# Masked attention over a dense graph: scores of two row tiles by seven block products in place of eight

### What is the reference?

```python
# x: 4096 x 256, adj: 4096 x 4096, W_Q, W_K, W_V: 256 x 256, all float32
h = jnp.maximum(_layernorm(x, axis=-1), 0.0)
HQ = h @ W_Q
HK = h @ W_K
scores = jnp.einsum('nd,md->nm', HQ, HK) * adj / sqrt(256)
x = x + softmax(scores, axis=1) @ (h @ W_V)
```

### What was edited?

Tiles 0 to 3 are done as before. Tiles 4 to 31 are done in 14 pairs (256 rows). For a pair and 1024 columns, the scores are a 2 by 2 block product (two row tiles, two halves of the depth, two chunks of 512 columns): eight block products of three matmuls each. The new code forms it by the Winograd form of Strassen's method with seven block products. Per pair, GpSimd forms four sums and differences of the blocks of `g` and splits all seven operands into high and low parts; once, in the first stage, it forms the four sums of key blocks for each 1024 columns (`t_hi`, `t_lo`; 16 operations of 512 columns for each of the four blocks).

The products share partial sums. ScalarE copies the first product from bank A into bank B and later bank B into bank D (`seed_b`, `seed_d`), so that further products are added onto them in PSUM, and it copies product 5 to SBUF (`keep_p5`); VectorE adds it to two of the four results. The adjacency multiplication is now done by chunks of 512 columns, in four functions `finish_*`, each tied to its own wait. The adjacency is loaded by quarters of a tile. `parts` has two buffers in place of four; its room is used for the new arrays. `g` is computed for two tiles at once. After the last score product, TensorE has the weighing of the end of tile 29 and of tiles 30 and 31 left.

```diff
+M_TOP = 4.0
...
-        parts = sb("parts", [P, PAIRS, 2, PAIR], F16)
+        parts = sb("parts", [P, 2, 2, PAIR], F16)
...
+        gf = sb("gf", [P, PRODUCTS, P])
+        ga = sb("ga", [P, 2, 2, PRODUCTS, P], F16)
+        p5 = sb("p5", [P, 2, BANK])
+        b22 = sb("b22", [P, BANK])
...
+        t_hi = sb("t_hi", [P, PAIRS, DC, PAIR], F16)
+        t_lo = sb("t_lo", [P, PAIRS, DC, PAIR], F16)
...
+        bank_a = ps_s[:, 0, 0:BANK]
+        bank_b = (ps_s[:, 0, BANK:PAIR], ps_s[:, 1, 0:BANK])
+        bank_d = ps_s[:, 1, BANK:PAIR]
+        bank_e = ps_g[:, 0, :]
...
+            for t in range(2):
+                for q in range(PAIRS):
+                    transpose_pair(0, t, q)
+                    load_adj(0, t + ABUFS, q)
+            store_tile(0, 0)
+            def tile(i, j, ahead):
+                for q in range(PAIRS):
+                    transpose_pair(i, j, q)
+                    if ahead:
+                        load_adj(i, j + ABUFS, q)
+                    if q == 1:
+                        load_residual(i, j)
+                store_tile(i, j - 1)
...
+            def whole(dst, c, d, half):
+                cols = slice((2 * c + half) * BANK, (2 * c + half + 1) * BANK)
+                nc.gpsimd.tensor_tensor(dst, ht_hi[:, d, cols], ht_lo[:, d, cols], ALU.add).then_inc(t_step, 1)
+            def less(dst, a, b):
+                nc.gpsimd.tensor_tensor(dst, a, b, ALU.subtract).then_inc(t_step, 1)
+            def high(c, d, half, src):
+                nc.gpsimd.tensor_copy(t_hi[:, c, d, half * BANK:(half + 1) * BANK], src).then_inc(t_step, 1)
+            def low(c, d, half, src):
+                cols = slice(half * BANK, (half + 1) * BANK)
+                return nc.gpsimd.tensor_tensor(t_lo[:, c, d, cols], src, t_hi[:, c, d, cols], ALU.subtract)
+            r1 = p5[:, 0, :]
+            r2 = p5[:, 1, :]
+            r3 = b22[:, :]
+            for c in range(PAIRS):
+                step = 15 * c
+                pool.wait_ge(ht_lo_done, 2 * c + 2)
+                if c == PAIRS - 1:
+                    pool.wait_ge(v_lo_done, GROUPS)
+                if c > 0:
+                    pool.wait_ge(t_built, c)
+                whole(r1, c, 0, 1)
+                whole(r2, c, 0, 0)
+                whole(r3, c, 1, 1)
+                pool.wait_ge(t_step, step + 2)
+                less(r2, r1, r2)
...
+                low(c, 1, 0, r2).then_inc(t_built, 1)
+            for n in range((TILES - FIRST) // 2):
+                step = 5 * n
+                pool.wait_ge(gf_ready, n + 1)
+                nc.gpsimd.tensor_tensor(gf[:, S1], gf[:, S3], gf[:, A22], ALU.add).then_inc(combined, 1)
+                pool.wait_ge(combined, step + 1)
+                nc.gpsimd.tensor_tensor(gf[:, S2], gf[:, S1], gf[:, A11], ALU.subtract).then_inc(combined, 1)
+                nc.gpsimd.tensor_tensor(gf[:, S3], gf[:, A11], gf[:, S3], ALU.subtract).then_inc(combined, 1)
+                pool.wait_ge(combined, step + 2)
+                nc.gpsimd.tensor_tensor(gf[:, S4], gf[:, A12], gf[:, S2], ALU.subtract).then_inc(combined, 1)
+                pool.wait_ge(combined, step + 4)
+                nc.gpsimd.tensor_copy(ga[:, n % 2, 0], gf[:]).then_inc(combined, 1)
+                pool.wait_ge(combined, step + 5)
+                nc.gpsimd.tensor_tensor(ga[:, n % 2, 1], gf[:], ga[:, n % 2, 0], ALU.subtract).then_inc(ga_ready, 1)
...
+            def product(dst, n, operand, hi, lo, fresh):
+                nc.tensor.matmul(dst, ga[:, n % 2, 0, operand, :], hi, start=fresh, stop=False,
+                                 skip_group_check=True)
+                nc.tensor.matmul(dst, ga[:, n % 2, 0, operand, :], lo, start=False, stop=False,
+                                 skip_group_check=True)
+                return nc.tensor.matmul(dst, ga[:, n % 2, 1, operand, :], hi, start=False, stop=True,
+                                        skip_group_check=True)
+            def keys(b, d, half):
+                cols = slice((2 * b + half) * BANK, (2 * b + half + 1) * BANK)
+                return ht_hi[:, d, cols], ht_lo[:, d, cols]
+            def sums(b, d, half):
+                cols = slice(half * BANK, (half + 1) * BANK)
+                return t_hi[:, b, d, cols], t_lo[:, b, d, cols]
+            def products_1_5(i, n, b):
+                first = isinstance(i, int) and 2 * i + n == 0
+                if b == 0:
+                    pe.wait_ge(ga_ready, lin(i, 2, n + 1))
+                if first and b == 0:
+                    pe.wait_ge(scaled, PAIRS * FIRST - 1)
+                else:
+                    pe.wait_ge(c11_scaled, block_count(i, n, b))
+                product(bank_a, n, A11, *keys(b, 0, 0), True).then_inc(p1_full, 1)
+                if first:
+                    pe.wait_ge(t_built, b + 1)
+                if not (first and b == 0):
+                    pe.wait_ge(p5_kept, block_count(i, n, b))
+                product(bank_e, n, S1, *sums(b, 0, 0), True).then_inc(p5_full, 1)
+            def products_2_6(i, n, b):
+                pe.wait_ge(b_seeded, block_count(i, n, b + 1))
+                product(bank_a, n, A12, *keys(b, 1, 0), False).then_inc(c11_full, 1)
+                product(bank_b[b % 2], n, S2, *sums(b, 1, 1), False).then_inc(u2_full, 1)
+            def products_3_7(i, n, b):
+                pe.wait_ge(d_seeded, block_count(i, n, b + 1))
+                product(bank_b[b % 2], n, S4, *keys(b, 1, 1), False).then_inc(c12_full, 1)
+                product(bank_d, n, S3, *sums(b, 0, 1), False).then_inc(u3_full, 1)
+            def product_4(i, n, b):
+                pe.wait_ge(c22_added, block_count(i, n, b + 1))
+                product(bank_d, n, A22, *sums(b, 1, 0), False).then_inc(c21_full, 1)
...
+            def turn(i, v, more):
+                j = 2 + 2 * v
+                products_1_5(i, v, 1)
+                weigh_values(i, j - 1, 6)
+                products_3_7(i, v, 0)
+                weigh_values(i, j - 1, 7)
+                products_2_6(i, v, 1)
+                weigh_values(i, j, 0)
+                product_4(i, v, 0)
+                weigh_values(i, j, 1)
+                products_1_5(i, v, 2)
+                weigh_values(i, j, 2)
+                products_3_7(i, v, 1)
+                if more:
+                    g_pair(i, v + 1)
+                weigh_values(i, j, 3)
+                products_2_6(i, v, 2)
+                weigh_values(i, j, 4)
+                product_4(i, v, 1)
+                weigh_values(i, j, 5)
...
             def high_parts(i, j, q):
-                if not (isinstance(i, int) and UNROLL * i + j == 0):
-                    act.wait_ge(turned[q], lin(i, 16 * UNROLL, 16 * j))
+                if q >= 2:
+                    act.wait_ge(turned[q - 2], lin(i, 16 * UNROLL, 16 * (j + 1)))
+                elif not (isinstance(i, int) and UNROLL * i + j == 0):
+                    act.wait_ge(turned[q + 2], lin(i, 16 * UNROLL, 16 * j))
                 act.wait_ge(exp_done, lin(i, UNROLL * PAIRS, PAIRS * j + q + 1))
-                nc.scalar.copy(parts[:, q, 0, :], prob[:, j % ABUFS, q * PAIR:(q + 1) * PAIR]
+                nc.scalar.copy(parts[:, q % 2, 0, :], prob[:, j % ABUFS, q * PAIR:(q + 1) * PAIR]
                                ).then_inc(high_done, 1)
...
+            def copy_g_pair(i, n):
+                act.wait_ge(gp_full, lin(i, 2, n + 1))
+                if not (isinstance(i, int) and 2 * i + n == 0):
+                    act.wait_ge(ga_ready, lin(i, 2, n))
+                nc.scalar.copy(gf[:, 0:4].rearrange("p k n -> p (k n)"), ps_g[:, 1, :]).then_inc(gf_ready, 1)
+            def seed_b(i, n, b):
+                act.wait_ge(p1_full, block_count(i, n, b + 1))
+                if isinstance(i, int) and 2 * i + n == 0 and b < 2:
+                    act.wait_ge(scaled, PAIRS * FIRST - 1 + b)
+                else:
+                    act.wait_ge(c12_scaled, block_count(i, n, b - 1))
+                nc.scalar.copy(bank_b[b % 2], bank_a).then_inc(b_seeded, 1)
+            def keep_p5(i, n, b):
+                act.wait_ge(p5_full, block_count(i, n, b + 1))
+                if isinstance(i, int) and 2 * i + n == 0 and b < 2:
+                    act.wait_ge(t_built, PAIRS)
+                else:
+                    act.wait_ge(c22_scaled, block_count(i, n, b - 1))
+                nc.scalar.copy(p5[:, b % 2, :], bank_e).then_inc(p5_kept, 1)
+            def seed_d(i, n, b):
+                act.wait_ge(u2_full, block_count(i, n, b + 1))
+                if isinstance(i, int) and 2 * i + n == 0 and b == 0:
+                    act.wait_ge(scaled, PAIRS * FIRST)
+                else:
+                    act.wait_ge(c21_scaled, block_count(i, n, b))
+                nc.scalar.copy(bank_d, bank_b[b % 2]).then_inc(d_seeded, 1)
...
+            def turn(i, v, more):
+                j = 2 + 2 * v
+                seed_b(i, v, 1)
+                keep_p5(i, v, 1)
+                exp_pair(i, j, 2)
```

(148 more changed lines are left out.)

295 lines of the change are left out of this document (212 added, 83 removed).

### Where does the old version spend its time?

The page is one execution under the profiler, slowest core; times in us unless marked ns, Lnnn a source line. Parts: engine busy times, 40 slices in busy tenths (PEclk is TensorE's granted clock), DMA queues, the critical chain, the costliest instruction groups (busy, mean ns, idle before and its releaser), DMA issues.

```text
span 745.6 us, 11541 instructions
## 1 busy us (share of the span) xinstructions
PE 723.2 (97%) x4240; PEld 403.2 (54%) x4240; DVE 407.5 (55%) x700; ACT 351.7 (47%) x511; POOL 1.4 (0%) x9
## 2 busy tenths in 40 slices
PE   3899999999999999999999999999999999999996
PEld 2675555555555555555555555555555555555553
DVE  5776555546555455555455545555555465555543
ACT  4677554333555533345554333455543335555342
POOL 0000000000000000000000000000000000000000
PEclk9999999999999999999999999999999999999999
DMA  9616989888888788887988787888877788885457
GB/s 314 238 69 170 241 202 214 208 171 213 219 224 221 208 210 189 184 219 209 234 209 208 201 187 196 220 213 231 212 211 191 177 209 220 223 222 116 83 118 125
DMA packets 285120, 147.82 MB, mean 198 GB/s; under 512 B 267952, under 2 KB 281008, under 8 KB 281008
## 3 DMA queue, kind: packets, MB, share of 16 engines
q1 hardware_dynamic: 284560, 147.09, 78.9%
q10 hardware_dynamic: 544, 0.52, 0.3%
HBM read 76.28 MB, written 4.19 MB: 108 GB/s over the span
## 4 chain that ended last, share of the span: by engine, by line
PE 91%; DVE 4%; ACT 3%; DMA 2%; issue 0%; DVEq 0%; ACTq 0%
PE ps_s L324 43%; PE ps_o L340 29%; PE ps_o L342 15%; PE ps_g L306 3%; PE ps_o L296 1%; DVE v_hl L538 1%; DMA parts_t<-parts 1%; DVE ht_lo L531 1%; DMA prob<-in_x_dram 1%; DVE bn L511 1%; ACT prob L400 1%; ACT prob L472 1%; ACT ht_hi L412 1%; PE ps_s L269 1%; DVE prob L564 0%; ACT parts L480 0%
## 5 line engine op out<-in xcount | busy, mean ns | idle before, releaser
L340 PE MATMUL ps_o<-v_hl,parts_t 128*128 128x512 f16 x1024 | 346.0, 379 | 2.5 <-DMA parts_t<-parts 2.5
L342 PE MATMUL ps_o<-v_hl,parts_t 128*128 128x256 f16 x1024 | 279.1, 273 | 0.0
L570 DVE TENSOR_TENSOR parts<-prob,parts 128x1024 f16<-128x1024 f32 x128 | 156.8, 1225 | 158.3 <-ACT parts L480 158.3
L564 DVE CUSTOM_DVE_ANT_0 prob<-ps_s,prob,p_max 128x1024 f32<-128x1024 f32 x96 | 123.0, 1282 | 145.5 <-PE ps_s L324 145.5
L324 PE MATMUL ps_s<-ht_hi,g_hi 128*128 128x512 f16 x512 | 194.1, 379 | 1.1 <-DVE ht_lo L531 1.1
L324 PE MATMUL ps_s<-ht_lo,g_hi 128*128 128x512 f16 x512 | 194.0, 379 | 0.0
L324 PE MATMUL ps_s<-ht_hi,g_lo 128*128 128x512 f16 x512 | 194.0, 379 | 0.0
L466 ACT ACTIVATE exp_bias<-p_max,neg_exp_scale 128x1 f32<-128x1 f32 x32 | 9.4, 294 | 347.1 <-DVE p_max L564 347.1
L340 PEld LDWEIGHTS ps_o<-v_hl,parts_t 128*128 128x128 f16 x1024 | 100.2, 98 | 120.4 <-DMA parts_t<-parts 3.3
L472 ACT ACTIVATE prob<-prob,exp_bias,exp_scale 128x1024 f32<-128x1024 f32 x128 | 158.7, 1240 | 1.1
L480 ACT CAST parts<-prob 128x1024 f16<-128x1024 f32 x128 | 133.8, 1045 | 6.2
(11 more groups left out here) (71 smaller groups left out, 275.0 us busy)
## 6 DMA issues: line engine op xcount, KB each, us to landing
prob<-in_adj_dram SPq DMA_DIRECT2D x32, 2048.0 KB, 7.9
prob<-in_x_dram SPq DMA_DIRECT2D x8, 512.0 KB, 11.0
x_out<-in_x_dram SPq DMA_DIRECT2D x32, 128.0 KB, 2.1
out_dram<-x_out SPq DMA_DIRECT2D x32, 128.0 KB, 2.4
parts_t<-parts SPq DMA_TRANSPOSE x128, 4.5
w_in<-in_L_gnn_W_Q_dram ACTq DMA_DIRECT2D x1, 256.0 KB, 5.1
w_in<-in_L_gnn_W_V_dram SPq DMA_DIRECT2D x1, 256.0 KB, 5.9
w_in<-in_L_gnn_W_K_dram ACTq DMA_DIRECT2D x1, 256.0 KB, 6.4
```

What stands on the lines that cost most here:

```text
L340: nc.tensor.matmul(ps_o[:, j % 2, :], parts_t[:, q, 0, col, :], v_hl[:, m, :], start=(m == 0), stop=False)
L342: last = nc.tensor.matmul(ps_o[:, j % 2, 0:D], parts_t[:, q, 1, col, :], v_hl[:, m, 0:D], start=False, stop=(m == TILES - 1))
L564: nc.vector.tensor_tensor_reduce(out=v, in0=ps_s[:, q % 2, :], in1=v, scale=1.0, scalar=start, op0=ALU.mult, op1=ALU.max, accum_out=p_max[ ...
L570: nc.vector.tensor_tensor(parts[:, q, 1, :], prob[:, j % ABUFS, q * PAIR:(q + 1) * PAIR], parts[:, q, 0, :], ALU.subtract).then_inc(low_do ...
```

### How fast was the old version?

| what | value |
|---|---|
| median of three runs | 746.89 us |
| the profiled execution | 747.37 us |
| its span | 745.6 us |
| TensorE (PE), busy | 723.2 us (97%), 4240 matmuls |
| VectorE (DVE), busy | 407.5 us (55%), 700 instructions |
| ScalarE (ACT), busy | 351.7 us (47%), 511 instructions |
| GpSimd (POOL), busy | 1.4 us, 9 instructions |
| transfers on the main DMA queue | 147.09 MB, 78.9% of 16 engines' span |
| transposing transfers | 128, 4.5 us from issue to landing (median) |
| chain that ended last, by engine | PE 91%, DVE 4%, ACT 3%, DMA 2% |
| of it, the score matmuls (L324) | 43% |
| of it, the weighing matmuls (L340, L342) | 29% and 15% |

### What did the forecast say?

The prediction took TensorE to bound the kernel from about 100 us on: 746.9 us less 36 us of removed products, plus 6 us of waits and 5 us at the end, or 722 us; range 711 to 742 us.

### What happened to the run time?

The kernel now needs 3.3% less time.

The changed kernel takes 722.12 us (median of 4 runs, 721.83 to 723.56), the kernel before 747.03 us in the same runs. The ratio is 0.967, with a 95% interval of 0.9659 to 0.9682. The profiled execution is the slowest of the four, 723.56 us; its span is 721.8 us.

What follows compares the result with a forecast made beforehand.

Steps and rivals of the forecast that it cites:

- The removed work: Paired tiles on TensorE: seven products in place of eight save 1.29 us per tile, 36 us over 28 tiles.
- the bound: TensorE's time for the whole kernel once 36 us leave it: 711 us.
- The waits of the paired stage: Paired stage: TensorE now and then waits on VectorE and ScalarE, 0.4 us per pair, 6 us in all.
- the ring: Paired stage: last scaling, copy into bank D, next high part, through VectorE and ScalarE; 9 to 10.6 us per block.
- The work of VectorE: Paired stage: additions, scaling pieces, low parts and a tile's result take about 8 of 10 us per block.
- The transfers: DMA share goes from 82% to about 88%, and transposes land somewhat later.
- The end: Kernel's end: more weighing without score work beside it, two buffers of parts, transposes up to 6.4 us; about 5 us more.
- GpSimd ready in time: First stage: the sums on GpSimd fall there and should be ready before the first pair.
- The sum: Whole kernel: 746.9 - 36 + 6 + 5, or 722 us.
- The slower side: Paired stage: a ring of 11 us per block, with hand-overs and late transposes, gives 764 us; slower has chance 0.11.

### Why the prediction came out at the measured time, and where it erred

Main cause: the paired stage was set by TensorE, and four of its 32 block products per pair went away. With eight products put back, everything else left as it is, the kernel took 753.0 us against 722.1 us: 31 us are due to the removed product. A pair of tiles takes 40.64 us in place of 42.87 us. The rest of the change costs 6 us.

**The removed work (36 us) and the bound (711 us): right.** The prediction took the time of the six matmuls of one chunk of 512 columns, 1.29 us, from each of 28 tiles. These matmuls did go, and 31 us of them show in the time.

**The waits of the paired stage (6 us, 0.4 us a pair): right in size, wrong in cause, and so luck.** A pair lasts 0.46 us longer than its matmuls. The prediction put this on the ring from VectorE's last scaling over ScalarE's copy and high part back to VectorE. No wait of TensorE for the copy into bank D shows in the trace. The work of VectorE, put at about 8 us for a block of 1024 columns of a pair, was 7.2 us (84.9 us busy in 120). Half of the excess was the place of one scaling in VectorE's order, behind a low part: with these two exchanged a pair took 40.40 us and the kernel 719.7 us. The other half goes with a limit that the prediction did not have, the transfers: with that exchange the queue that issues them waited for only 2.5 of 120 us.

**The transfers ("DMA, at 82%, goes to about 88%"): the step that failed.** The share in the paired stage went from 0.82 to 1.06. The prediction scaled the share with the shorter time, as if a packet took as long as before. With eight products put back and every load and transpose as in the new kernel, at 42.86 us a pair, the share was 0.87, a transpose landed after 3.7 us (median, 240 to 360 us) and the queue that issues the transfers waited for 51 of 120 us. At 40.64 us a pair these were 1.06, 5.2 us and 13.7 us: the same transfers in 5% less time took much longer each. The new form of the loads, a quarter of a tile each, had no term of its own either, and it matters, one way or the other with the schedule. With the loads by quarters alone, the kernel before took 757.5 us, 10.5 us more, at 87.7% of the main queue in place of 78.9%. With the loads by whole tiles put back, the new kernel took 751.0 us, 28.9 us more.

The new limit stands at about 40.4 us a pair: with two of the three matmuls of one product (product 5) left out, which takes 1.73 us of TensorE work from a pair, the period stayed at 40.59 us, and with the scaling moved ahead it was 40.40 us with these two matmuls and without them. With half of the adjacency loads left out beside these two matmuls, the scaling in its old place, it fell to 39.48 us and the kernel from 717.1 to 705.1 us; with half of the low parts left out in its place, which takes about 4 us of work a pair from VectorE, it fell to 40.18 us only.

The Trainium skill, "DMA: Bandwidth & Descriptors", section "Latency and other measured facts", gives 261 GB/s for a DMA transpose with a non-contiguous middle dimension, measured in one kernel, and 350 to 400 GB/s for the contiguous case. Here a transpose of 512 KB lands 3.6 us after its issue in the last 30 us of the kernel, where no adjacency is loaded; by that time, start-up included, it is 144 GB/s. The measured time decides here.

As an estimate from this case's rows: eight transposes of 3.63 us, and 4 MB of adjacency and 0.5 MB of residuals and results at the 389 to 407 GB/s that the first stage reached between 10 and 30 us, come to about 41 us a pair when nothing overlaps. That is near the period seen, but it is no proof: with the 4.5 us that a transpose took before the change, the same sum gives 48 us, and a pair took 42.87 us there.

**The end (5 us): right, though not all of it by the two buffers.** It lost 4.2 us against the kernel before. TensorE waited there for transposes for 4.8 us in place of 2.5 us, and behind the longest wait, 2.4 us, it ran at the 1.2 GHz level for about 3.2 us, which cost some 1.6 us (an estimate from the distances of the matmuls). With four buffers of parts for the last two tiles the kernel took 720.5 us: 1.7 us of the loss are the two buffers'. In that kernel the first wait, 2.5 us for the first parts of tile 30, and the slow stretch behind it stayed.

**GpSimd ready in time: right.** The last key sum ended at 97.0 us, and the first paired product began at 112.2 us. About 3 us were lost outside the paired stage and the end, most of them in the first stage, and the sum had no term for them. The key sums do slow VectorE there (below), but that this cost the 3 us is not shown: in the kernel with product 5 cut to one of its three matmuls, where the same sums ran, TensorE's last wait for the low part of v (the values) ended at 65.6 us, against 68.3 us in the kernel after and 65.9 us before. The granted clock from 20 to 30 us was 0.97, 0.80 and 0.93 in these three, so the clock is a rival, and no run took the two apart.

**The sum.** It met the time, 722 against 722.1 us, in part by luck: the waits came to the forecast size by another cause, about 3 us of the first stage had no term, and the end and the waits together cost 1 to 2 us less than was counted.

**The slower side (764 us by a ring of 11 us a block).** It stayed out. But a pair with matmuls of 38.45 us still took 40.59 us, and 40.40 us with the scaling moved ahead, so the next limit already stood some 0.2 us above the 40.18 us of matmuls that seven products need.

### What carries over to other kernels?

When a change takes work from the bounding engine, work out the period of every other stage, the transfers and their issuing queue included, and put it beside the new period: the gain ends at the second largest. A DMA share of 0.82 did not mean room for a 5% shorter loop: with the new loads it was 0.87 at the old period, and 1.06 at the new one. Such a share does not scale with the time, so look also at how long the issuing queue still waits for work. To learn how near the next limit is, leave out a little more of the bounding work: here leaving out 24 us of matmuls gave 5 us, and a pair hardly changed. Compare the period of the stage and not only the whole time, since 2.6 us of that difference arose ahead of the stage.

### What did the runs show of the hardware that was not expected?

**How long a transpose's issue holds its queue went with how busy the DMA engines were.** With the loads by quarters, medians in 240 to 360 us: 1.6 us at a DMA share of 0.69 (half of the adjacency left out), 1.6 us at 0.87 (eight products), 3.2 us at 1.06 (the kernel after), 3.9 us at 1.09 (product 5 cut to one matmul). So it is not the amount of loads as such: the kernel with eight products loads all of the adjacency. With the loads by whole tiles the median was 1.6 us at a share of 0.80, but single issues took up to 6.5 us. A queue that issues transposes and loads in one order passes the delay on to both.

**VectorE was slowed by GpSimd.** While GpSimd formed the key sums, VectorE's low part, which reads both its operands in SBUF, took 1558 ns on average, and 1224 ns in the same stretch before the change; the low part of v, which reads one of its operands in PSUM, took 1221 and 1223 ns. Groups by form in the first 112 us, kernel after:

```profile
L975 DVE TENSOR_TENSOR parts<-prob,parts 128x1024 f16<-128x1024 f32 x8 | 12.5, 1558 | 2.2 <-ACT parts L755 2.2
...
L902 DVE TENSOR_TENSOR v_hl<-ps_o,v_hl 128x1024 f16<-128x1024 f32 x8 | 9.8, 1221 | 7.9 <-ACT v_hl L686 7.9
```

The Trainium skill, "SBUF — State Buffer", section "Who interferes with whom", says that a VectorE instruction with two SBUF inputs contends with a GpSimd instruction that reads SBUF, and one with at most one SBUF input, outside its 2-port modes, does not. The trace agrees, with 1558 against 1224 ns and 1221 against 1223 ns.

**The granted clock fell after a short wait.** It was 1.00 until TensorE had waited 2.4 us from 690.8 us on, and 0.62 on average from 692.5 to 697 us, where the first matmuls of 512 columns took 0.42 to 0.43 us each from start to start. In the kernel before, where the waits at the end were 0.9 and 1.6 us, this distance stayed at 0.21 to 0.23 us. Kernel after (start us, us, what, the wait ahead of it):

```profile
693.24 0.61 PE L535 MATMUL ps_o<-v_hl,parts_t 128*128 128x512 f16 x1 [2.41 <-DMA parts_t<-parts]
693.63 0.42 PE L537 MATMUL ps_o<-v_hl,parts_t 128*128 128x256 f16 x1
693.85 0.63 PE L535 MATMUL ps_o<-v_hl,parts_t 128*128 128x512 f16 x1
694.27 0.42 PE L537 MATMUL ps_o<-v_hl,parts_t 128*128 128x256 f16 x1
```
